# Residual biases as products, masks shared among three engines, and a last hidden block in halves, in a new order of the steps

## What was changed

The residual biases (wo_b, ff2_b) are no longer added by GpSimd: they are split into a high and a low row, and a product with a column of signs adds them in PSUM ahead of the `wo` and `f2` products. Of the four score banks of a mask step, VectorE masks three; ScalarE copies the fourth and GpSimd selects in place. The reciprocal root of the row normalization takes one step of higher order and one plain step instead of three plain ones. The low parts of the last two hidden tiles are made by VectorE, and the last tile goes through its steps in two halves of 256 tokens. ORDER is a new list with other banks, and KEEP_BUSY holds 74 products in place of 106.

```diff
+MASKED = PAIRS_A - 1
...
-KEEP_BUSY = {("spread", 0, 0, 0): 6, ("look", 0, 0, 0): 1, ("turn", 0, 0, 0): 10, ("q_bias", 0, 0, 0): 2,
-             ("kv", 0, 0, 0): 4, ("sum", 0, 0, 0): 3, ("state", 1, 0, 0): 4, ("sum", 1, 0, 0): 7,
-             ("unit", 1, 0, 0): 16, ("wo", 1, 0, 0): 1, ("f1", 0, 0, 0): 1, ("f1", 0, 0, 3): 1, ("conv", 0, 1, 0): 6,
-             ("sum", 0, 1, 0): 4, ("unit", 0, 1, 0): 9, ("wo", 0, 1, 0): 3, ("turn", 0, 3, 0): 6, ("f1", 0, 1, 0): 4,
-             ("f1", 1, 1, 0): 5, ("head", 0, 0, 0): 4, ("f2", 1, 1, 0): 3, ("b_turn", 0, 0, 0): 5,
-             ("gram", 0, 1, 0): 1}
+KEEP_BUSY = {("spread", 0, 0, 0): 6, ("look", 0, 0, 0): 1, ("kv_bias", 0, 0, 0): 3, ("kv", 0, 0, 0): 4,
+             ("kv", 0, 0, 1): 2, ("qk", 1, 0, 1): 4, ("unit", 0, 0, 0): 4, ("wo", 0, 0, 0): 2, ("sum", 1, 0, 0): 2,
+             ("unit", 1, 0, 0): 5, ("f2", 1, 0, 0): 1, ("turn_v", 0, 1, 0): 4, ("state", 1, 1, 0): 3,
+             ("sum", 1, 1, 0): 6, ("f1", 0, 1, 0): 4, ("turn", 0, 4, 0): 13, ("head", 0, 0, 0): 4,
+             ("f1", 1, 1, 1): 6}
...
-        elif step == "bias":
-
-            if l == 0:
-                pool.wait_ge(rows_in, 32)
-            pool.wait_ge(xn_made[s], 2 * l + 2)
-            pool.wait_ge(ln_act[s], 2 * l + 1)
-            bias = (b_f2 if l % 2 else b_o)[:, l // 2, :]
-            pool.tensor_tensor(x[s][:], x[s][:], bias.unsqueeze(1).to_broadcast([P, J, D]),
-                               ALU.add).then_inc(x_step[s], 1)
+        elif step == "mask":
+
+            pool.wait_ge(att_copied, mask_at[s, l, j])
+            scores_of_pair = att[uses.place["att", s, l, j]][:, :, PAIR * MASKED:, :]
+            pool.affine_select(scores_of_pair, scores_of_pair, [[0, 2], [0, PAIR], [1, P]], ALU.is_ge, 0.0,
+                               base=1 - P, channel_multiplier=1).then_inc(att_selected, 1)
...
+        elif step == "biases_low":
+
+            dve.wait_ge(w_high, high_at["biases_high", 0])
+            dve.tensor_copy(signs[:], col["signs"])
+            dve.scalar_tensor_tensor(out=biases[:], in0=bias_rows[:], scalar=col["second"], in1=bias_high[:].bitcast(F32),
+                                     op0=ALU.mult, op1=ALU.subtract).then_inc(prep, 1)
...
-            for g in range(PAIRS_A):
+            for g in range(MASKED):
...
-            for n in range(3):
-                dve.wait_ge(g, k + 3 + 3 * n)
-                dve.tensor_tensor(yy[s][:], y[s][:], y[s][:], ALU.mult).then_inc(g, 1)
-                dve.wait_ge(g, k + 4 + 3 * n)
-                dve.tensor_tensor(yy[s][:], yy[s][:], mh[s][:], ALU.mult).then_inc(g, 1)
-                dve.wait_ge(g, k + 5 + 3 * n)
-                if n < 2:
-                    dve.scalar_tensor_tensor(out=y[s][:], in0=yy[s][:], scalar=1.5, in1=y[s][:],
-                                             op0=ALU.add, op1=ALU.mult).then_inc(g, 1)
-                else:
-                    spread = [P, J * HEADS, HD]
-                    dve.scalar_tensor_tensor(out=sq[s][:], in0=yy[s][:].unsqueeze(2).to_broadcast(spread),
-                                             scalar=1.5, in1=y[s][:].unsqueeze(2).to_broadcast(spread),
-                                             op0=ALU.add, op1=ALU.mult).then_inc(g, 1)
+            dve.wait_ge(g, k + 3)
+            dve.tensor_tensor(yy[s][:], y[s][:], y[s][:], ALU.mult).then_inc(g, 1)
+            dve.wait_ge(g, k + 4)
+            dve.tensor_tensor(yy[s][:], yy[s][:], m2[s][:], ALU.mult).then_inc(g, 1)
+            dve.wait_ge(g, k + 5)
+            dve.tensor_scalar(m2[s][:], yy[s][:], 0.375, -1.25, ALU.mult, ALU.add).then_inc(g, 1)
+            dve.wait_ge(g, k + 6)
+            dve.tensor_tensor(yy[s][:], yy[s][:], m2[s][:], ALU.mult).then_inc(g, 1)
+            dve.wait_ge(g, k + 7)
+            dve.scalar_tensor_tensor(out=y[s][:], in0=yy[s][:], scalar=1.875, in1=y[s][:],
+                                     op0=ALU.add, op1=ALU.mult).then_inc(g, 1)
+
+            dve.wait_ge(g, k + 8)
+            dve.tensor_tensor(yy[s][:], y[s][:], y[s][:], ALU.mult).then_inc(g, 1)
+            dve.wait_ge(g, k + 9)
+            dve.tensor_tensor(yy[s][:], yy[s][:], mh[s][:], ALU.mult).then_inc(g, 1)
+            dve.wait_ge(g, k + 10)
+            spread = [P, J * HEADS, HD]
+            dve.scalar_tensor_tensor(out=sq[s][:], in0=yy[s][:].unsqueeze(2).to_broadcast(spread),
+                                     scalar=1.5, in1=y[s][:].unsqueeze(2).to_broadcast(spread),
+                                     op0=ALU.add, op1=ALU.mult).then_inc(g, 1)
...
+        elif step == "mask":
+
+            if l == 0:
+                for n in range(STREAMS):
+                    act.wait_ge(x_step[n], 1)
+            uses.wait_free(act, ("att", s, l, j))
+            act.wait_ge(p_qk[s], 2 * J * l + PAIRS_A * j + MASKED + 1)
+            act.activation(att[uses.place["att", s, l, j]][:, :, PAIR * MASKED:, :],
+                           bank("qk", s, l, j, MASKED)[:].rearrange("p (n r t) -> p n r t", n=2, r=PAIR), ACT.Copy)\
+                .then_inc(att_copied, 1)
...
+    def add_biases(pe, out, n):
+
+        pe.wait_ge(prep, prep_at["biases_low", 0])
+        pe.matmul(out[:].rearrange("p (j d) -> p j d", j=J), signs[:].to_broadcast([P, P]),
+                  biases[:, n, :].unsqueeze(1).to_broadcast([P, J, D]), start=True, stop=False,
+                  skip_group_check=True)
...
-            out = claim(pe, "wo", s, l, inputs=[(oTn_made, l + 1)])
+                pe.wait_ge(rows_in, 48)
+            out = claim(pe, "wo", s, l)
+            add_biases(pe, out, l)
+            pe.wait_ge(oTn_made[s], l + 1)
             for j in range(J):
                 ins = pe.matmul(out[:, D * j:D * j + D], oTn[s][:, P * j:P * j + P], w_o[l],
-                                start=True, stop=True)
+                                start=False, stop=True, skip_group_check=True)
...
-            inputs = [(gl_made, FC * l + f + 1)]
-            out = claim(pe, "f2", s, l, inputs=inputs) if f == 0 else bank("f2", s, l)
-            if f > 0:
-                pe.wait_ge(gl_made[s], FC * l + f + 1)
+            out = claim(pe, "f2", s, l) if f == 0 else bank("f2", s, l)
+            if f == 0:
+                add_biases(pe, out, LAYERS + l)
+            pe.wait_ge(gl_made[s], FC * l + f + 1)
             for j in range(J):
                 ins = pe.matmul(out[:, D * j:D * j + D], gl[s][:, f, P * j:P * j + P],
-                                w_f2[l][:, f, :], start=(f == 0 and j == 0), stop=(f == FC - 1),
+                                w_f2[l][:, f, :], start=False, stop=(f == FC - 1),
...
+    def tokens(s, b, n):
+
+        return slice(TOK // 2 * n, TOK // 2 * n + TOK // 2) if (s, b) == LAST else slice(0, TOK)
+
+    def low_on_vector(s, b):
+
+        return s == LAST[0] and b >= LAST[1] - 1
...
-            uses.wait_free(dve, ("hid", s, b))
-            dve.tensor_tensor(hid[:, uses.place["hid", s, b], :], silu[:, uses.place["silu", s, b], :],
-                              bank("b_up", s, b)[:], ALU.mult).then_inc(hid_made[s], 1)
+            if n == 0:
+                uses.wait_free(dve, ("hid", s, b))
+            t = tokens(s, b, n)
+            dve.tensor_tensor(hid[:, uses.place["hid", s, b], t], silu[:, uses.place["silu", s, b], t],
+                              bank("b_up", s, b)[:, t], ALU.mult).then_inc(hid_made[s], 1)
+
+        elif step == "hid_low" and low_on_vector(s, b):
+
+            dve.wait_ge(hid_high[s], b + n + 1)
+            if n == 0:
+                dve.wait_ge(hid_low[s], b)
+            half, halves, t = uses.place["hid", s, b], uses.place["hids", s, b], tokens(s, b, n)
+            dve.tensor_tensor(hids[1][:, halves, t], hid[:, half, t], hids[0][:, halves, t].bitcast(F32),
+                              ALU.subtract).then_inc(hid_low[s], 1)
 
         elif step == "add":
...
-            dve.wait_ge(p_down[s], HC)
+            dve.wait_ge(p_down[s], HC + (b if s == LAST[0] else 0))
...
-            act.wait_ge(hid_made[s], b + 1)
-            uses.wait_free(act, ("hids", s, b))
-            act.activation(hids[0][:, uses.place["hids", s, b], :], hid[:, uses.place["hid", s, b], :],
+            act.wait_ge(hid_made[s], b + n + 1)
+            if n == 0:
+                uses.wait_free(act, ("hids", s, b))
+            t = tokens(s, b, n)
+            act.activation(hids[0][:, uses.place["hids", s, b], t], hid[:, uses.place["hid", s, b], t],
                            ACT.Copy).then_inc(hid_high[s], 1)
...
-            pe.wait_ge(hid_low[s], b + 1)
+            pe.wait_ge(hid_low[s], b + n + 1)
             halves = uses.place["hids", s, b]
-            for j in range(J):
+            for j in (range(NB * n, NB * n + NB) if (s, b) == LAST else range(J)):
```

More of the change, by code:

```diff
@@ L49 @@
 PAIRS_A = HEADS // PAIR
+MASKED = PAIRS_A - 1
 GK_SLOTS, ATT_SLOTS = 2, 2
 START_UP = ("ids", "spread", "hot", "look", "kv_high", "kv_low", "kv_bias", "kv_add", "q_high", "q_low", "q_bias", "q_add", "q_parts",
```

(90 more changed lines are left out.)

135 lines of the change are left out of this document (64 added, 71 removed).

## The computation

```python
def scan_attn(x, ...):                       # H = 8 heads of 16, S = 256
    q, k, v = heads(x @ qk + qb), heads(x @ kk + kb) / sqrt(16), heads(x @ vk + vb)
    k, v = causal_fft_conv(sb, k), causal_fft_conv(sb, v)
    Z = einsum('bhsd,bhse->bhsde', v, k)
    gates = relu(Z.reshape(B, H, S, 256) @ gk + gb) ** 2 + EPS
    attn = cumsum(gates * Z, 2) / (cumsum(gates, 2) + EPS)
    o = einsum('bhsd,bhsde->bhse', q, attn)
    o = o / maximum(norm(o, axis=3), EPS)
    return merge(o) @ ok + ob

def tower(tokens):                           # D = 128, two layers
    x = embed[tokens] + PE
    for i in range(2):
        x = x + scan_attn(ln(x, ...), ...)                        # its last bias: wo_b
        x = x + gelu(ln(x, ...) @ ff1_k[i] + ff1_b[i]) @ ff2_k[i] + ff2_b[i]
    return ln(x, ...) @ out_k + out_b        # 256 wide

h = tower(x)
h = h + attn(layernorm(h), W_q, W_k, W_v, W_o)    # linear attention, 16 heads of 64
h = h + ffn(layernorm(h), w_gate, w_up, w_down)   # (silu(gate) * up) @ down, 768 hidden
```

## The kernel as it stood

| | |
|---|---|
| median of 3 runs | 257.74 us (257.66 to 257.84) |
| the profiled execution's own time | 256.67 us |
| its span on the slowest core (8 cores: 253.0 to 254.9) | 254.9 us |
| busy: TensorE, its weight loads | 242.9 us (95%), 216.3 us (85%) |
| busy: VectorE, ScalarE, GpSimd | 155.1 us (61%), 93.3 us (37%), 54.5 us (21%) |
| chain that ended last, by engine | PE 84%, DVE 9%, issue 2%, POOL 2% |
| products with zeros (L1657), PE busy | 30.7 us |

### One profiled run, no edit

How to read it: one execution, slowest core, us unless ns; L and a number is a source line. 1 busy time by engine, 2 the same in 40 slices (tenths; PEclk the granted TensorE clock), 3 DMA queues, 4 the chain that set the end, 5 groups by cost and what they waited for, 6 DMA issues and landing times.

```text
span 254.9 us, 5691 instructions; the slowest of 8 cores (253.0 to 254.9 us)
## 1 busy us (share of the span) xinstructions
PE 242.9 (95%) x2316; PEld 216.3 (85%) x2316; DVE 155.1 (61%) x413; ACT 93.3 (37%) x180; POOL 54.5 (21%) x48
## 2 busy tenths in 40 slices
...
GB/s 163 310 329 337 312 31 3 3 0 1 4 3 0 3 3 0 3 0 4 165 0 3 0 0 3 4 3 0 0 3 5 0 3 0 3 0 0 0 85 82
DMA packets 3564, 11.87 MB, mean 47 GB/s; under 512 B 337, under 2 KB 1745, under 8 KB 2898
## 3 DMA queue, kind: packets, MB, share of 16 engines
...
...
## 4 chain that ended last, share of the span: by engine, by line
PE 84%; DVE 9%; issue 2%; POOL 2%; POOLq 1%; ACT 0%; DVEq 0%; ACTq 0%
PE ps L1601 8%; PE ps L1657 8%; PE ps L1495 8%; PE ps L1497 7%; PE ps L1496 7%; PE ps L1616 4%; PE ps L1027 4%; PE ps L1106 3%; PE ps L1546 3%; PE ps L1562 3%; PE ps L861 3%; PE ps L972 3%; PE ps L863 2%; PE ps L862 2%; PE ps L1044 2%
## 5 line engine op out<-in xcount | busy, mean ns | idle before, releaser
L1657 PE MATMUL ps<-zeros 128*128 128x128 f32 x212 | 30.7, 295 | 1.3 <-DVE ones L547 1.3
L1657 PEld LDWEIGHTS ps<-zeros 128*128 128x128 f32 x212 | 28.3, 207 | 2.7 <-DVE ones L547 1.2
L533 POOL TENSOR_TENSOR rstd<-var,minus_half 128x4 f32<-128x4 f32 x10 | 10.3, 1033 | 78.7 <-DVE var L628 78.7
L1318 POOL TENSOR_TENSOR hids_low<-hid,hids_high 128x512 fp32r<-128x512 f32 x12 | 16.2, 1350 | 32.3 <-ACT hids_high L1484 32.3
L709 DVE TENSOR_TENSOR att<-ps,masks 128x512 f32<-128x512 f32 x32 | 19.7, 683 | 1.2 <-PE ps L1027 1.1
L798 ACT ACTIVATE xn<-x,shift,rstd 128x128 f32<-128x128 f32 x20 | 8.8, 488 | 29.0 <-DVE shift L634 28.9
L1106 PE MATMUL ps<-w_f,wide 128*128 128x128 f32 x128 | 15.9, 276 | 0.1
L1399 DVE TENSOR_TENSOR hid<-silu,ps 128x512 f32<-128x512 f32 x12 | 8.2, 686 | 12.6 <-ACT silu L1477 8.1
L1106 PEld LDWEIGHTS ps<-w_f,wide 128*128 128x128 f32 x128 | 15.1, 192 | 0.9 <-ACT wide L856 0.5
L1299 POOL TENSOR_TENSOR brstd<-bvar,minus_half 128x4 f32<-128x4 f32 x4 | 4.0, 1012 | 48.4 <-DVE bvar L1337 48.4
L856 ACT ACTIVATE wide<-ps,columns 128x512 f32<-128x512 f32 x16 | 10.8, 687 | 7.4 <-PE ps L863 7.3
...
## 6 DMA issues: line engine op xcount, KB each, us to landing
...
raw_wg<-in_w_gateT SPq DMA_DIRECT2D x1, 768.0 KB, 19.7
...
```

Source lines behind the costliest of these rows:

```text
L533: pool.tensor_tensor(rstd[s][:], var[s][:], minus_half[:], ALU.pow)\
L1318: pool.tensor_tensor(hids[1][:, halves, :], hid[:, half, :], hids[0][:, halves, :].bitcast(F32), ALU.subtract).then_inc(hid_low[s], 1)
L1657: pe.matmul(bank(*name)[:, 0:P], zeros[:], zeros[:], start=True, stop=True)
```

## Forecast, written ahead of the run

TensorE was taken to bound the kernel, 95% of the span busy, partly with zeros. Zeros 7.3 us less 1.9 for bias products (net 5.4) plus tail 1.6 made 7 at best; 2.7 given back: 253.5 us, 8 in 10 between 249.5 and 258.5.

## On the chip

New time over old: 0.9726, so faster.

The changed kernel takes 250.61 us (250.1 to 250.75) against 257.7 us: a ratio of 0.9726 (0.9705 to 0.9747), 7.1 us faster. The prediction was 253.5 us, 4.2 us faster. One of the runs further down (masks on VectorE, GpSimd held) rests on a single undisturbed execution and has no interval.

What follows compares the result with a forecast made beforehand.

Steps and rivals of the forecast that it cites:

- Products with zeros, 7.3 us less: TensorE's filler products cut from 106 to 74: 32 fewer at 0.23 us save 7.3 us, only where waits are replaced.
- VectorE's relief, 5.5 us: VectorE loses 8 of 32 masks, 5.5 us in all, in the filled stretches, and one step per normalization.
- The GpSimd adds hardly stand on the chain; the products that replace them cost 1.9 us: Removing eight GpSimd bias adds mostly loosens the order; eight 512-column products on TensorE cost 1.9 us more.
- The tail, 1.6 us: Last hidden tile in halves, low part on VectorE: second half ends earlier, last product half covered, about 1.6 us saved.
- 2.7 us given back to new waits and clock: Some 2.7 us of the gain lost to waits that fillers no longer cover and to TensorE's clock.
- The other side, 261 us: Rival: dependences set the waits, TensorE idles as before, pays for bias products and loses clock; about 261 us; slower 0.21.

## Looking back

### Why the prediction was right, and where it was too small

The main cause: the new list feeds TensorE 9.1 us less of products with zeros while its idle time grows by only 0.6 us, and it can do so only because VectorE no longer makes a quarter of the masks and GpSimd no longer adds the biases. The list alone, with all the old parts, took 262.73 us, 5.0 us slower than before; the parts alone, in the old list, took 255.1 us, 2.6 us faster; both together took 250.61 us, 7.1 us faster. Neither alone is the gain.

- **Products with zeros, 7.3 us less, real only where something replaces the wait.** Right in its condition, a little small in size. Their busy time fell by 9.1 us (30.7 to 21.6), TensorE's other work grew by 2.5 us and its idle time by 0.6 us (12.0 to 12.6), which leaves the 6.0 us by which the span fell. That they are only worth what replaces the wait was shown by leaving 32 of them out of the kernel before: 258.13 us, 0.24% slower, with a wait of 3.1 us for the root chain (VectorE's small steps for the reciprocal root of the row normalization) where the longest run of zeros, 3.67 us, had been. At that very place the changed kernel gains little: from the start of the product ahead of that run to the product behind it are 4.1 us instead of 4.5, with 10 records of zeros for 32, four products of the other stream, and 1.2 us of waiting.
- **VectorE's relief, 5.5 us in the stretches that matter.** Right as a condition (it had no term of its own in the sum), though the relief also shows where no filling stood. With all masks back on VectorE, and GpSimd made to wait where its masks had been, the kernel took 256.95 us in one execution, 6.3 us more; TensorE waited up to 2.3 us, at 34 us, for a bank that the masks had to free, and between 20 and 40 us the old list had no products with zeros.
- **The GpSimd adds hardly stand on the chain; the products that replace them cost 1.9 us.** This step failed. With the biases back on GpSimd, right behind the scaling of the layer norm, and eight products fewer, the kernel took 253.09 us, 2.5 us more than the changed one: in the new list the exchange does not cost 1.9 us, it saves 2.5. One add of 1.27 us meets the root chain of the other stream, a step of which then takes 1.20 us instead of 0.19; TensorE ran dry for most of 2 us, and its clock was at half (0.50) in the next stretch. The Trainium skill ("SBUF — State Buffer", "Who interferes with whom") says that a VectorE instruction with two inputs in SBUF contends with a GpSimd instruction that reads SBUF, over a shared pair of ports that is locked for one of them. The trace agrees: the root step of 1.20 us has two inputs in SBUF and ended 0.05 us after the add.
- **The tail, 1.6 us.** Right; with the last tile whole the kernel took 252.51 us, 1.9 us more.
- **2.7 us given back to new waits and clock.** This term failed, and it is nearly the whole difference between 253.5 and 250.6 us: the sum ahead of it stood at 7 us of gain, and 7.1 were measured. That the sum fits so well is partly luck, as its parts missed both ways (9.1 us of filling for 7.3, a saving for the 1.9 us of the biases). Waits took less than was given back: up to 240 us TensorE idles 7.9 us instead of 6.8. The clock gave instead of taking: its mean on the slowest core rose from 0.987 to 0.999. Before, a wait of 2.0 us for the layer norm in front of the head left TensorE at half clock (0.50 from 123 to 125 us); in the new list 13 products with zeros run ahead of that wait (3.07 us), the wait is 1.4 us, and the clock stays full. The list alone, with the old parts, kept the full clock there too (1.00 from 115 to 140 us), and the new parts in the old list did not (0.71 from 120 to 125 us on the slowest core), so this comes from the list; whether from the 13 products or from the shorter wait was not tried. The Trainium skill ("TensorE: Matmul & The Clock Gate", "What's actually happening") has only the two rates, 2.4 and 1.2 GHz, the lower one after idleness; the 0.50 of these two microseconds is the lower one.
- **The other side, 261 us, with waits as long as before and a lost clock.** It did not come, but it was no empty fear: the order alone (262.73 us) and the order with the masks on VectorE (264.56 us) are just that, with a mean granted clock of 0.974 on their slowest cores.

What stays open: the shorter root chain was not tried by itself. The order alone lies 12.1 us above the changed kernel; masks (6.3, from a single execution with GpSimd held), biases (2.5) and tail (1.9) are 10.7 of it, and the remaining 1.4 us are the root chain or what the parts do to each other.
